# An encoder's column filter from two overlapping groups of 128 input columns in place of two halves of 112

**Trace summary.** How to read it: one execution, slowest core, us unless ns; L and a number is a source line. 1 busy time by engine, 2 the same in 40 slices (tenths; PEclk the granted TensorE clock), 3 DMA queues, 4 the chain that set the end, 5 groups by cost and what they waited for, 6 DMA issues and landing times.

```text
span 1790.7 us, 69361 instructions
## 1 busy us (share of the span) xinstructions
PE 1753.9 (98%) x31540; PEld 1506.5 (84%) x31540; DVE 1377.6 (77%) x1807; ACT 1288.0 (72%) x1395; POOL 665.7 (37%) x449
## 2 busy tenths in 40 slices
PE   9999999999999999989999999999999999999997
PEld 9997999999999999975879888667877868996676
DVE  5665577777877877768788788888788887887875
ACT  5554666666666666667878787787878878787884
POOL 0005788888888888744003003011030030030000
PEclk9999999999999999999999999999999999999999
DMA  9884399888888888547999999999999999999994
GB/s 188 244 291 142 108 256 247 207 208 217 211 216 217 214 214 216 140 110 179 249 228 239 235 252 236 234 249 230 242 231 255 239 227 241 241 245 225 251 238 138
DMA packets 132966, 391.86 MB, mean 219 GB/s; under 512 B 49884, under 2 KB 50656, under 8 KB 118464
## 3 DMA queue, kind: packets, MB, share of 16 engines
q1 hardware_dynamic: 132672, 387.43, 83.7%
HBM read 258.88 MB, written 128.45 MB: 216 GB/s over the span
## 4 chain that ended last, share of the span: by engine, by line
PE 52%; ACT 1%; issue 1%; DVE 1%; POOL 0%; DVEq 0%
PE ps L1791 52%; ACT pool_of L1614 0%; DVE pool_of L1621 0%; DVE ps L2001 0%; POOL big L1396 0%; DVE tail L1980 0%; ACT big L1166 0%; ACT pool_of L1908 0%; ACT big L1892 0%; ACT big L1900 0%; ACT big L1179 0%; ACT pool_of L1608 0%; ACT ps L1635 0%; ACT ps L1929 0%; DVE tail L1994 0%
## 5 line engine op out<-in xcount | busy, mean ns | idle before, releaser
L1791 PE MATMUL ps<-big,tail 64*64 64x448 f16 x3840 | 331.1, 349 | 4.1 <-DVE ps L2001 1.2
L1791 PE MATMUL ps<-pool_of 64*64 64x448 f16 x5184 | 310.6, 352 | 10.5 <-DVE pool_of L1627 4.2
L1791 PE MATMUL ps<-big,pool_of 64*64 64x448 f16 x3552 | 306.2, 350 | 4.5 <-issue 3.7
L1791 PE MATMUL ps<-pool_of,tail 64*64 64x448 f16 x4896 | 304.0, 349 | 2.6 <-issue 2.6
L1292 DVE BATCH_NORM_STATS2 pool_of<-big 128x6 f32<-128x448 f32 x392 | 232.3, 616 | 78.5 <-DMA big<-in_x 78.4
L1791 PEld LDWEIGHTS ps<-pool_of 64*64 64x64 f16 x5184 | 219.9, 107 | 61.6 <-issue 10.7
L1791 PEld LDWEIGHTS ps<-pool_of,tail 64*64 64x64 f16 x4896 | 202.7, 106 | 53.6 <-issue 3.3
L1066 PE MATMUL ps<-pool_of 112*128 112x246 f16 x1344 | 218.8, 271 | 3.4 <-DVE pool_of L1280 1.4
L1070 PE MATMUL ps<-pool_of 112*128 112x168 f16 x1344 | 217.8, 243 | 0.0
L1791 PEld LDWEIGHTS ps<-big,tail 64*64 64x64 f16 x3840 | 182.4, 106 | 41.7 <-issue 3.9
L1791 PEld LDWEIGHTS ps<-big,pool_of 64*64 64x64 f16 x3552 | 174.5, 106 | 43.6 <-issue 6.6
(11 more groups left out here) (254 smaller groups left out, 3940.0 us busy)
## 6 DMA issues: line engine op xcount, KB each, us to landing
out<-tail SPq DMA_DIRECT2D x448, 224.0 KB, 3.6
big<-in_x SPq DMA_DIRECT2D x392, 224.0 KB, 5.2
pool_of<-in_x SPq DMA_DIRECT2D x139, 560.0 KB, 7.5
tail<-in_x SPq DMA_DIRECT2D x69, 560.0 KB, 7.7
pool_of<-row_filtered SPq DMA_DIRECT2D x110, 224.0 KB, 4.0
row_filtered<-big SPq DMA_DIRECT2D x2, 6272.0 KB, 22.8
pool_of<-in_x SPq DMA_DIRECT2D x30, 392.0 KB, 7.9
row_filtered<-big SPq DMA_DIRECT2D x4, 1568.0 KB, 9.1
```

The costliest lines, as they stand in the source:

```text
L1791: mm = pe.matmul(psum[bank + r][C * k:C * k + C, 0:NT], wt[i % 2][lanes, h, s, kx, :], v[u][lanes, rows_of(k), kx:kx + W], start=False, st ...
```

**Old kernel.**

| | before |
|---|---|
| time, median of 3 | 1794.45 us (1792.29 to 1796.72) |
| profiled execution | 1792.46 us, span 1790.7 us |
| TensorE busy | 1753.9 us (98%) |
| VectorE, ScalarE, GpSimd busy | 77%, 72%, 37% |
| DMA | 219 GB/s mean, 391.86 MB |
| filter matmuls L1066, L1069, L1070 | 1344 each: 246, 90 and 168 columns |

**Task.**

```python
def _circ(x, filt, dil, axis):
    return sum((fk * jnp.roll(x, -k * dil, axis=axis) for k, fk in enumerate(filt)))

def _swt2_level3(a):
    for dil in (1, 2):
        a = _circ(_circ(a, DEC_LO, dil, 1), DEC_LO, dil, 2)
    d = 4
    aL = _circ(a, DEC_LO, d, 1)
    aH = _circ(a, DEC_HI, d, 1)
    cA = _circ(aL, DEC_LO, d, 2)
    cH = _circ(aL, DEC_HI, d, 2)
    cV = _circ(aH, DEC_LO, d, 2)
    cD = _circ(aH, DEC_HI, d, 2)
    return (cA, cH, cV, cD)
...
res = conv3x3(x, W_id, b_id)
cA, cH, cV, cD = _swt2_level3(x[0])
low_att = _attention(cA[None], ...)
high_att = _attention(high, ...)      # high: cH, cV, cD stacked
dmt = jnp.concatenate([low_att, high_att], axis=1)
out = jax.nn.leaky_relu(conv3x3(dmt, W_enc, b_enc), 0.01)
return out + res                      # the layer adds x to it
```

**Modification.** A column tile t needs only input columns 4t-1 to 4t+53. Before, the 224 input columns lie as two halves of 112 on 112 partitions; tiles 0 to 14 contract the first half alone, and tiles 15 to 28 and 42 to 55 both. Now there are two windows of 128 columns on 128 partitions: columns 0 to 127, and 111 to 238, which wraps round. `row_filtered` has 16 more columns, a copy of columns 0 to 15, written from the same rows. Tiles 0 to 18 use the first window alone, tiles 28 to 46 the second alone, and tiles 19 to 27 and 47 to 55 both; each column's coefficient stands in one window only.

```diff
+SECOND = HALF - 1
+WRAP = 16
+ALONE = 19
...
-    fw = fw.reshape(H, 2 * VW)
...
+    windows = np.zeros((P, 2, 2 * NI, NTILE))
+    fw = fw.reshape(H, 2 * NI, NTILE)
+    for t in range(NTILE):
+        for w in np.nonzero(fw[:, :, t].any(axis=1))[0]:
+            h = t // (NTILE // 2) if t % (NTILE // 2) < ALONE else int(w >= SECOND)
+            windows[(w - SECOND * h) % H, h, :, t] = fw[w, :, t]
...
-    scratch = nc.dram_tensor("row_filtered", (2, HALF, H, P), F32, kind="Internal").ap()
+    scratch = nc.dram_tensor("row_filtered", (H + WRAP, H, P), F32, kind="Internal").ap()
...
-            s_in = [carve(HALF, 2 * CH * P, F32, "w (h r e) -> w h r e", h=2, r=CH) for k in range(2)]
+            s_in = [carve(P, 2 * CH * P, F32, "w (h r e) -> w h r e", h=2, r=CH) for k in range(2)]
...
+def columns_at(wc):
+
+    return ((HALF * wc, HALF), (H, WRAP))[:2 - wc]
+
+
+def window(scratch, h, r, count):
+
+    return scratch[SECOND * h:SECOND * h + P, r:r + count, :].rearrange("w r e -> w (r e)")
...
-                sp.dma_start(scratch[wc, :, HR * hh + first:HR * hh + HR, :].rearrange("w r e -> w (r e)"),
-                             rows[hh][:, first:HR, :, :].rearrange("w r s c -> w (r s c)")).then_inc(rows_out[hh], 16)
+                for w, n in columns_at(wc):
+                    sp.dma_start(scratch[w:w + n, HR * hh + first:HR * hh + HR, :].rearrange("w r e -> w (r e)"),
+                                 rows[hh][0:n, first:HR, :, :].rearrange("w r s c -> w (r s c)")).then_inc(rows_out[hh], 16)
...
-                for wc in range(2):
-                    sp.dma_start(s_in[u % 2][:, wc, 0:rows_of(u), :].rearrange("w r e -> w (r e)"),
-                                 scratch[wc, :, CH * u + 1:CH * u + 1 + rows_of(u), :].rearrange("w r e -> w (r e)"))\
-                      .then_inc(step_in[u % 2], 16)
+                for h in range(2):
+                    sp.dma_start(s_in[u % 2][:, h, 0:rows_of(u), :].rearrange("w r e -> w (r e)"),
+                                 window(scratch, h, CH * u + 1, rows_of(u))).then_inc(step_in[u % 2], 16)
...
                     def both(v):
-                        return tiles(v)[:, :, 2:NTILE].rearrange("p i (h t) -> p i h t", h=2)[:, :, :, 13:27]
+                        return tiles(v).rearrange("p i (h t) -> p i h t", h=2)[:, :, :, ALONE:NTILE // 2]
...
-                        pe.matmul(tiles(o)[:, :, 15:NTILE], lhs[:, 1, a, :], tiles(v)[:, :, 15:NTILE], start=(k == 0), stop=False)
+                        pe.matmul(tiles(o)[:, :, ALONE:NTILE], lhs[:, 1, a, :], tiles(v)[:, :, ALONE:NTILE], start=(k == 0), stop=False)
                     for k, (a, b) in enumerate(((0, 0), (0, 1), (1, 0))):
                         v = fw[:, 0, b, sw * VW:sw * VW + VW]
-                        pe.matmul(tiles(o)[:, :, 0:15], lhs[:, 0, a, :], tiles(v)[:, :, 0:15], start=False, stop=False)
+                        pe.matmul(tiles(o)[:, :, 0:ALONE], lhs[:, 0, a, :], tiles(v)[:, :, 0:ALONE], start=False, stop=False)
                         mm = pe.matmul(both(o), lhs[:, 0, a, :], both(v), start=False, stop=(k == 2))
```

**Forecast.** The encoder's loop was taken as bound by TensorE. Shorter matmuls were to save 33.6 us, less 3 to 4 us for waits and the split write, giving 1764.5 us, range 1758 to 1779 us.

**Outcome.** About level: a run takes 0.47% less time than it did.

The kernel with the change takes 1785.83 us (median of 17 runs, 1779.17 to 1795.07) against 1793.99 us (17 runs, 1791.02 to 1801.45). The ratio is 0.9953, 95% interval 0.9942 to 0.9964: 8.2 us faster, where 29.5 were forecast. The profiled execution took 1782.91 us.

The account below looks back on a forecast made before the run.

Parts of the forecast that it names:

- The step that failed: Encoder waits of VectorE, DMA statistics and GpSimd, plus the split write of filtered rows: together take back 3 to 4 us.
- its size, 1.8 MB in all: Stage before the encoder: a second write of 16 wrapped columns is added, 1.8 MB in all.
- TensorE bounds the encoder: Encoder loop: TensorE busy 199.82 of 200 us at clock 1.00, so matmul columns taken away should come off the end.
- the forecast's 22.02 us: Encoder step length taken before the change; 28 such steps, each to lose 1.2 us.
- That term: Encoder filter matmuls: 504 columns a pass become 444, 0.075 us off each of 448 groups, 33.6 us in all.
- a group of nine matmuls: One output group of the encoder's filter, recurring every 0.69 us: to get shorter by 3 x 60 columns, 0.075 us.
- The forecast had seen the wait: Encoder: VectorE waits 2.2 us for statistics from DMA, where DMA is busy 0.85, about 0.92 after.
- The strongest way to a slower end: Encoder: transfers, not TensorE, set the step; 0.6 us of added transfer a step makes about 1811 us; slower, chance 0.03.
- The direction: Whole kernel: faster by over 0.3%, chance 0.93; within 0.3%, 0.04; slower, 0.03.

**Why the prediction was wrong.**

**The main cause.** The change gained 8.2 us where 29.5 were forecast. Of the 21.3 us between, some 12 are the added write of 16 columns, 896 KB each time, which holds up the row filter ahead of the encoder, and some 10 are the encoder's matmuls, which gave back less than their columns. Without that write the kernel took 1769.47 us in place of 1785.83, and with the same columns copied inside DRAM once the first write had landed, it took 1770.54 us. The buffer of filtered rows can't be refilled until both writes have landed. ScalarE and VectorE waited 7.5 us there (0.5 before), TensorE ran out of banks for 4.1 us, and then ran nearly 7 us at half its clock. The row filter ended at 187.7 us in place of 176.9. As an estimate from the trace: 0.9 us at its start, 4.1 and 0.5 of idling, 3.4 lost to the clock and 2.1 of idling at the second pair of writes make about 11 us.

**The step that failed** is the one that took 3 to 4 us off for all waits and the split write. The write by itself cost 16.4 us (14.9 by the ratios to the kernel before), and 13.3 us with the old matmul ranges. The prediction gave its size, 1.8 MB in all, and no wait for its landing. By bytes it is one seventh of the main write's 23 us, 3.3 us. It landed 29.5 us after its issue, some 6.7 us after the main one, and it stood between a full buffer and its refill. Issued ahead of the main write it took 13.3 us and put the main one back to 32.2 us; cut in seven pieces it still meant a wait of 7.2 us. The Trainium skill (SBUF — State Buffer, section Door 1: The DMA port swizzle) says that partitions 0 to 15 reach 4 of the 16 ports, with 104 GB/s measured there. An estimate from that figure is 8.8 us for 896 KB; the 13.3 us measured beside other transfers go the same way, but no run here read 16 other partitions, so the port is not shown to be the cause. Nor is it needed for a late landing: the copy inside DRAM, which reads none of these partitions, also took 24.5 us behind a main write, and 8.3 us without one. Which mechanism makes the small write late stays open; that the wait for its landing is the cost is shown.

**TensorE bounds the encoder, and columns taken away there shorten it: right in the steady steps, not in the first four.** TensorE stayed 199.92 us busy of 200, and a steady step fell from 21.67 to 20.62 us (the forecast's 22.02 us was a step with an additional VectorE instruction). With the write left out, the new matmul ranges against the old ones gave 23.9 us (1793.41 to 1769.47), where the sum had 33.6.

**That term was too large for two reasons.** First, a group of nine matmuls was to shorten by its 180 columns at 2.4 GHz, 0.075 us. A steady step of 16 groups shortened by 1.05 us, which is 0.066 us a group, or 29.4 us over 448 groups. The three of 222 columns lost what they should (0.33 to 0.30 us). The six of 114 and 108 columns went from 0.36 to 0.33 us, and 0.045 was due; each now costs some 9 ns over its columns, where the six of 90 and 168 had 6. Second, the encoder's first four steps (from a ScalarE instruction of the first to the same one of the fifth) were not shortened: with the old ranges three traces have 89.95, 91.40 and 89.87 us for them, with the new ones and no such write 89.83 and 89.51, where 4.2 us less were due. That is most of the other 5.5 us (29.4 less 23.9). In the trace without the write TensorE waited for VectorE 5.6 us from the end of the row filter to the end of these steps, and VectorE 16.8 us for statistics of the other images from DMA, at a DMA share of 0.89. That these waits are the reason is argued from the trace; no run took them away. The forecast had seen the wait, and took it as part of 3 to 4 us.

**The strongest way to a slower end was that transfers would come to set the step: it did not happen in the steady steps.** With 128-partition loads, no wrapped write and the old ranges the kernel took 1793.41 us, ratio 0.9999. The steady step kept TensorE busy at a DMA share of 0.90. In the first four steps transfers may hold the gain back, as just said.

**The direction was right, the range (1758 to 1779 us) was not.** It took both misses to leave it: as an estimate, 1764.5 us with only the matmul term corrected comes to about 1774, and with only the write corrected to 1776 or 1777. With the write off the path the kernel lands in the range, at 1770.54 us, though the matmul term was still some 10 us short of its sum.

**What to carry to other kernels.**

When a change adds even a small DMA, ask first who waits for it to land, and whether it frees a buffer for refilling; price it by the landing time of a like transfer behind the same neighbours on the queue, not by bytes. If it only makes a copy of data, take the copy from where the first write put it, after that has landed, so that nobody's buffer hangs on it. A short wait of TensorE is dearer than its length, when the clock drops behind it. And a gain per step, read in steady steps, is not due in steps that wait for something else.

**What the runs showed of the hardware that was not expected.**

- Of the two writes from the same buffer, 6272 KB from 112 partitions landed in about 23 us, and 896 KB from partitions 0 to 15 in 13.3 us ahead of it and 29.5 us behind it. Putting it first made ScalarE's wait 10.3 us in place of 7.5, and cutting it into seven pieces 7.2.
- A copy of 896 KB inside DRAM landed 24.5 us after its issue behind a main write, and 8.3 us after it with none under way; the kernel took 1770.54 us, against 1769.47 with neither copy nor added write.
- After a wait of 4.1 us TensorE's granted clock fell to 0.50 (1.2 GHz), less than 1 us after it had started again, and stayed there for nearly 7 us, though no engine kept it waiting for most of that. A lower clock also came with two waits of 1.38 and 0.92 us near 295 us in the encoder (0.50 from 298 to 300 us), told by the filter's own matmuls at 1.17 us a group in place of 0.63 (start, length):

```profile
295.47 0.47 PE L1082 MATMUL ps<-pool_of 128*128 128x222 f16 x3 [1.38 <-DVE pool_of L1319]
296.10 0.46 PE L1082 MATMUL ps<-pool_of 128*128 128x222 f16 x3
297.81 0.75 PE L1082 MATMUL ps<-pool_of 128*128 128x222 f16 x3 [0.92 <-DVE d_odd L1296]
298.96 0.77 PE L1082 MATMUL ps<-pool_of 128*128 128x222 f16 x3
300.13 0.77 PE L1082 MATMUL ps<-pool_of 128*128 128x222 f16 x3
301.06 0.46 PE L1082 MATMUL ps<-pool_of 128*128 128x222 f16 x3
```
